# Banded attention with routed feed-forward: output products of two steps joined, low parts and projections moved

**Profiler page.** How to read it: one execution, slowest core, us unless ns; L and a number is a source line. 1 busy time by engine, 2 the same in 40 slices (tenths; PEclk the granted TensorE clock), 3 DMA queues, 4 the chain that set the end, 5 groups by cost and what they waited for, 6 DMA issues and landing times.

```text
span 236.3 us, 5380 instructions
## 1 busy us (share of the span) xinstructions
PE 218.7 (93%) x1743; PEld 156.9 (66%) x1743; DVE 166.4 (70%) x424; ACT 172.2 (73%) x438; POOL 139.0 (59%) x186
## 2 busy tenths in 40 slices
PE   7689998898999799999999999998999999999973
PEld 7335774565666466776899999985677666675522
DVE  7887876798868987476777766765865776763403
ACT  8656477698777558777877877777787787788851
POOL 6699059543498889345055545565545957884550
PEclk9999999999999999999999999999999999999998
DMA  6999500861323936670011100106932110104101
GB/s 199 309 210 222 144 19 3 124 69 45 98 65 76 131 91 224 181 144 16 0 36 36 36 33 33 44 33 188 165 76 56 28 46 4 44 6 134 46 0 47
DMA packets 31513, 20.44 MB, mean 86 GB/s; under 512 B 13072, under 2 KB 28560, under 8 KB 31488
## 3 DMA queue, kind: packets, MB, share of 16 engines
q1 hardware_dynamic: 29728, 17.43, 32.5%
q0 software_dynamic: 1248, 2.57, 3.6%
q10 hardware_dynamic: 512, 0.13, 0.3%
HBM read 9.74 MB, written 5.13 MB: 63 GB/s over the span
## 4 chain that ended last, share of the span: by engine, by line
PE 69%; DVE 8%; ACT 6%; POOL 4%; DMA 4%; issue 4%; SPq 3%; ACTq 0%; DVEq 0%; POOLq 0%
PE ps L564 15%; PE ps L580 14%; PE ps L541 11%; PE ps L650 9%; PE ps L638 9%; SPq L417 3%; ACT probs L1145 3%; DMA qst<-mT 3%; PE ps L499 2%; PE ps L716 1%; PE ps L503 1%; POOL rstd L1376 1%; PE ps L617 1%; PE ps L656 1%; PE ps L515 1%
## 5 line engine op out<-in xcount | busy, mean ns | idle before, releaser
L1145 ACT ACTIVATE probs<-ps 128x256 f32<-128x256 f32 (+1 forms) x256 | 98.4, 445 | 36.0 <-PE ps L564 33.9
L814 DVE TENSOR_REDUCE mneg<-ps 128x1 f32<-128x320 f32 (+1 forms) x192 | 91.3, 528 | 29.3 <-PE ps L541 28.4
L564 PE MATMUL ps<-qst,kst 97*128 97x256 f32 (+1 forms) x256 | 87.7, 361 | 1.5 <-DMA qst<-mT 0.7
L564 PEld LDWEIGHTS ps<-qst,kst 97*128 97x128 f32 x256 | 47.2, 189 | 36.6 <-ACT probs L1145 20.6
L541 PE MATMUL ps<-kst,qst 96*128 96x320 f32 (+2 forms) x256 | 63.5, 299 | 1.8 <-DVE qst L996 0.8
L1343 POOL TENSOR_SCALAR_AFFINE_SELECT probs<-probs 128x512 f32<-128x512 f32 x48 | 31.3, 652 | 37.0 <-ACT probs L1145 36.4
L541 PEld LDWEIGHTS ps<-kst,qst 96*128 96x128 f32 x256 | 44.7, 190 | 6.7 <-DVE mneg L814 2.3
L580 PE MATMUL ps<-probs,vp 128*32 128x256 f32 (+1 forms) x512 | 47.3, 444 | 0.7 <-POOL probs L1349 0.5
L1349 POOL TENSOR_SCALAR_AFFINE_SELECT probs<-probs 128x512 f32<-128x512 f32 x48 | 31.2, 650 | 18.1 <-ACT probs L1145 18.1
L1354 POOL DMA_INDIRECT f_dram<-ysb,dest x23 | 22.5, 977 | 25.4 <-DVE ysb L925 25.4
L638 PE MATMUL ps<-zT,pool_ws 128*128 (+1 forms) x184 | 24.5, 276 | 0.3 <-ACT khl L1200 0.3
(11 more groups left out here) (144 smaller groups left out, 244.9 us busy)
## 6 DMA issues: line engine op xcount, KB each, us to landing
wall<-in_w_ffn_dram SPq DMA_DIRECT2D x8, 514.0 KB, 7.7
qst<-qhl SPq DMA_DIRECT2D x84, 32.0 KB
kst<-khl SPq DMA_DIRECT2D x9, 256.0 KB, 5.7
xn<-in_x_dram SPq DMA_DIRECT2D x8, 256.0 KB, 2.8
z_dram<-pool_ws SPq DMA_DIRECT2D x1, 1483.5 KB, 17.1
pool_ws<-z_dram SPq DMA_DIRECT2D x1, 1483.5 KB, 7.6
zrow<-f_dram SPq DMA_DIRECT2D x4, 256.0 KB, 3.5
wall<-in_b_dram SPq DMA_DIRECT2D x1, 512.0 KB, 3.7
```

The source lines that it names most:

```text
L564: nc.tensor.matmul(ps[:, st_bank(n), 0:P * (hi - lo)], kst[0:97, b % 2, g, P * kt:P * (kt + 1)], qst[0:97, u % QRING, P // QB * lo:P // QB ...
L814: nc.vector.tensor_reduce(dst, src, AX.X, ALU.max, negate=True).then_inc(s_max, 1)
L1145: nc.scalar.activation(probs[:, t % RING, j, 0:P * (hi - lo)], ps[:, st_bank(n), 0:P * (hi - lo)], ACT.Exp, scale=SCALE).then_inc(exp_done, 1)
```

**Old kernel.**

| | before |
|---|---|
| median of 3 runs | 237.95 us (237.95 to 238.57) |
| the profiled execution | 238.06 us, span 236.3 us |
| TensorE matmul busy | 218.7 us, 93% |
| ScalarE busy | 172.2 us, 73% |
| VectorE busy | 166.4 us, 70% |
| GpSimd busy | 139.0 us, 59% |
| score products (L564) | 256, busy 87.7 us |
| maxima products (L541) | 256, busy 63.5 us |
| output products (L580) | 512 passes, busy 47.3 us |

**Reference program.**

```python
xn = layernorm(x)                                   # x: 4 x 512 x 128
q, k, v = heads(Wq), heads(Wk), heads(Wv)           # of xn; 16 heads of 8
attn = einsum('bhqd,bhkd->bhqk', q, k) * SCALE
attn = softmax(where(abs(i - j) <= 128, attn, -inf))
s = (attn @ v).reshape(B, S, 128) @ Wo.T
# each token: the expert e of 8 with the largest affinity
h = relu(layernorm(xn, ln_g[e], ln_b[e]) @ w1[e].T + b1[e])   # 128 -> 512
y = xn + h @ w2[e].T + b2[e]
f = alpha * y + (1 - alpha) * xn                    # alpha = sigmoid(affinity)
out = x + s * silu(f)
```

**Patch.**

`weighted` no longer runs once a step for step t - 2 but in every second step, for steps t - 3 and t - 2 together. The exponentials' buffer has four slots in place of three, one for each key tile, in its own width. VectorE makes the low part of a projection behind the first maximum of the step, not ahead of it. Projections, value products, turns, the second unit's turned maxima and the expert tables move to other steps.

```diff
-    RING = 3
+    RING = QT
...
-    VALUES_AT = (6, 26, 38)
+    KEYS_AT = (3, 14, 33)
+    QUERIES_AT = (5, 18, 35)
+    VALUES_AT = (8, 26, 38)
+    O_TURN_AT = (11, 20, 27, 34, 43, 51, 59)
...
-    TABLES_AT = 17
+    TABLES_AT = 22
...
-            if t == maxima_known(v):
+            if t == maxima_known(v) + (v == 2):
                 tasks.append((t, "max_t", v))
-        if t == 3 or g == 0 and 1 <= b < B - 1 and kt == b - 1:
-            tasks.append((t, "k_proj", b + 1))
-        if t == 4 or g == 0 and 1 <= b < B - 1 and kt == 2:
-            tasks.append((t, "q_proj", b + 1))
+        if t in KEYS_AT:
+            tasks.append((t, "k_proj", KEYS_AT.index(t) + 1))
+        if t in QUERIES_AT:
+            tasks.append((t, "q_proj", QUERIES_AT.index(t) + 1))
...
-        if kt == 3 and u % 2 == 0 and 2 <= u < UNITS:
-            tasks.append((t, "o_turn", u // 2 - 1))
+        if t in O_TURN_AT:
+            tasks.append((t, "o_turn", O_TURN_AT.index(t)))
...
-        probs = sb("probs", [P, RING, 4, 3 * P])
+        probs = sb("probs", [P, 4 * sum(P * (q_tiles(kt)[1] - q_tiles(kt)[0]) for kt in range(QT))])
...
+        def probs_of(t):
+            width = [P * (hi - lo) for lo, hi in map(q_tiles, range(QT))]
+            kt = t % QT
+            o = 4 * sum(width[:kt])
+            return probs[:, o:o + 4 * width[kt]].rearrange("p (j q) -> p j q", j=4)
...
-                if LAG <= t < STEPS + LAG and not FFN_AT <= t < FFN_AT + LAG:
+                if t % 2 and t > LAG and t != FFN_AT + 1:
+                    weighted(t - LAG - 1)
                     weighted(t - LAG)
...
-                if t >= 1:
-                    for kind, arg in tasks_at(t - 1):
+                done_before = tasks_at(t - 1) if t >= 1 else []
+                for kind, arg in done_before:
+                    if kind not in ("q_proj", "k_proj"):
                         task(kind, arg)
                 if t == FFN_AT:
                     feed_forward()
                 if t < MAX_STEPS:
                     for n in range(first_item(t), first_item(t + 1)):
                         maxima(n)
+                        for kind, arg in done_before:
+                            if n == first_item(t) and kind in ("q_proj", "k_proj"):
+                                task(kind, arg)
```

More of the change, by code:

```diff
@@ L580, in weighted @@
                     mm = nc.tensor.matmul(ps[32 * j:32 * j + 32, PV, P * lo:P * hi],
-                                          lhs_v(b, kt, g, j), probs[:, t % RING, j, 0:P * (hi - lo)],
+                                          lhs_v(b, kt, g, j), probs_of(t)[:, j, :],
                                           start=(kt == 0 and g % 2 == 0),
@@ L1144, in exponentials @@
                     act.wait_ge(pv_done, t - RING + 1)
-                nc.scalar.activation(probs[:, t % RING, j, 0:P * (hi - lo)], ps[:, st_bank(n), 0:P * (hi - lo)],
+                nc.scalar.activation(probs_of(t)[:, j, :], ps[:, st_bank(n), 0:P * (hi - lo)],
                                      ACT.Exp, scale=SCALE).then_inc(exp_done, 1)
@@ L1341, in mask @@
                 if kt > 0:
-                    v = probs[:, t % RING, :, 0:P]
+                    v = probs_of(t)[:, :, 0:P]
                     last = nc.gpsimd.affine_select(out=v, in_=v, compare_op=ALU.is_ge, fill=0.0, base=0,
@@ L1347, in mask @@
                 if kt < QT - 1:
-                    v = probs[:, t % RING, :, w - P:w]
+                    v = probs_of(t)[:, :, w - P:w]
                     nc.gpsimd.affine_select(out=v, in_=v, compare_op=ALU.is_ge, fill=0.0, base=0,
```

**Outcome.** The kernel now needs 1.7% more time.

The change made the kernel slower: a median of 242.89 us (four runs: 241.53, 241.75, 244.04 and 247.0) against 238.26 us for the kernel before in the same comparison. The ratio is 1.0169, with a 95% interval of 1.0088 to 1.0251. All ratios here leave out executions more than 1.5% above the fastest of the same kernel, and the profiled execution of the changed kernel, 247.0 us with a span of 245.3 us, is one of these: TensorE's granted clock was down for longer in it than in the other three (mean 0.979 against 0.984 to 0.993), so its slow stretches weigh more than in the median.

A forecast was written before the change was run, and what follows sets the result against it. Away from start and tail, TensorE was taken to bound the kernel. From 237.95 us, joined pairs -7.0, low parts -2.5, late query copies +2.0 and stalls +3.0 gave 233.4 us; predicted 233.5 us, between 229.0 and 238.2 us.

The forecast's parts named there:

- Gain of a joined pair: Output products of two steps back to back: 0.13 us between halves plus 0.19 us, 0.32 us in 22 pairs, 7.0 us saved.
- The second term of 0.19 us: At each joined pair, one slow first score behind an output product is saved: 0.37 - 0.18 = 0.19 us.
- Stalls of the bursts: Two steps without a product between leave ScalarE and VectorE less time to catch up: 0.13 us per pair, about 3 us lost.
- Late query copies: Second batch's query projection moves from step 4 to 5; step 9's maxima wait for its copies: about 2 us lost.
- Low parts behind the first maximum: Most of TensorE's waits for low parts come back: 1.6 us at projections, about as much at other tasks, say 2.5 us.
- The way to the other side: Slower kernel: bursts stall 0.45 us in each of 22 pairs, late query copies cost 3 us, about 241 us; chance slower 0.14.

**Why the prediction was wrong.**

The main cause of the slowdown is that three tasks whose results leave TensorE by copies were moved one step later: the query projections of steps 4 and 34 and the turned maxima of the second unit. With these three put back (and one turn that had taken step 34) and everything else of the change kept, the ratio to the kernel before fell from 1.0169 (1.0088 to 1.0251) to 1.0019 (0.9978 to 1.0061). The joined products, which were to pay for all, gained nearly nothing where they were undisturbed, so nothing stood against that loss. Two parts of the forecast failed, then: the gain, and the price of the late copies. Without the copies its terms make 237.95 - 7.0 - 2.5 + 3.0 = 231.5 us, 2.7% faster; the kernel with the three tasks put back came out even.

- **Gain of a joined pair (the output products of two steps run back to back): predicted 0.32 us gross, 0.19 us after stalls, in 22 pairs; measured 0.04 us.** This step of the sum failed. Steps 42 to 62, with ten pairs, took 232.90 - 192.22 = 40.68 us in the trace of the changed kernel against 223.90 - 182.42 = 41.48 us before. Of these 0.80 us only 0.27 us came in the seven pairs up to step 56, which the sum had counted (30.36 against 30.63 us), 0.04 us each; the other 0.53 us came in the three pairs from step 56 to 62, where no maxima are left and the sum had put the gain at nothing. The saving between the two products was right: they took 1.21 us together, not 0.57 + 0.78 us. The second term of 0.19 us, one slow first score less, did not appear. The chain of waits of the changed kernel over steps 30 and 31:

```profile
111.65 1.22 PE ps L589 x16
112.86 0.37 PE ps L573
...
114.04 0.54 PE ps L573 x2
...
115.69 1.21 PE ps L589 x16
```

  The chain of the kernel before over the same seam:

```profile
108.25 0.21 PE ps L564
...
109.03 0.32 PE ps L564
```

  Where no product stands between two steps, the last score of one and the first of the next took 0.54 us together; before, with a product between them, they took 0.21 and 0.32 us. The eight scores with their maxima took 115.69 - 112.86 = 2.83 us against 1.40 + 1.29 = 2.69 us before. TensorE's weight load at that seam waited for ScalarE, as the timeline of the changed kernel shows:

```profile
114.20 0.19 PEld L573 LDWEIGHTS ps<-qst,kst 97*128 97x128 f32 x1 [0.19 <-ACT probs L1159]
```

  So at this seam the time saved at the products went into waiting for exponentials: ScalarE ran eight of them without a pause from 113.28 to 116.12 us, and only three banks lie between it and TensorE. This is read from one place of one trace; no run here had more banks.

- **Stalls of the bursts (eight scores in a row feed rings of three banks): predicted 0.13 us a pair.** Where nothing else disturbs, the size was about right: with the 0.19 us gone from the gross gain, 0.13 - 0.04 = 0.09 us a pair went this way, 0.14 us in steps 30 and 31. Where low parts fall into a step that has lost its product it is worse, and that was not in the sum: the joined products alone, with all tasks in their old steps, made the kernel slower by 2.11% (1.015 to 1.0272), and TensorE waited there 3.9 us in four waits for maxima, 1.67 us of it at once behind a low part. With the other moved tasks and the new place of the low parts, and the three late tasks put back, these waits are down to 0.2 us, one of 1.1 us for a low part itself has come, and the whole comes out even. Which of those other changes repaired it no run separates.

- **Late query copies: predicted 2 us, once.** The mechanism was right, and the size was too small in three ways. The first wait was 3.5 us where it had been 0.6. The projection of step 34, also one step later, was left out of the sum, and TensorE waited 2.3 us for its copies at step 40. And the clock was not thought of: around each wait it fell to 0.50. The pair of products behind the first wait took 2.29 us instead of 1.22:

```profile
60.39 2.29 PE ps L589 x16
```

  The two places together made the profiled run 5.41 + 3.76 = 9.17 us longer. The prediction also read the path of the first set, 41.33 to 55.40 us in the kernel before, as all copies. Its first 3.6 us, up to the first issue at 44.94 us, are the projection and its high and low parts, and in the changed kernel these took 4.0 us (43.75 to 47.79 us), after a start 2.4 us later. With the tasks moved but no product joined, the same two waits (5.0 us) and the slow clock were there and the kernel took 246.99 us.

- **The maxima row moved from step 5 to 6: not priced.** In the full change its wait hardly shows (0.59 us at step 8, ahead of the longer one). With only the query projections put back it came forth at 1.65 us, and the kernel stayed at 1.011 (1.0042 to 1.0179). In that trace steps 8 to 62 took 172.12 us, as good as before (171.87 us; 180.81 us in the full change), so the loss behind step 8 went with the query projections, and what the row costs lies ahead of step 8. Because the interval of 1.0042 to 1.0179 overlaps both others, how the loss divides between queries and row is not settled by the times; that the three together are the loss is.

- **Low parts behind the first maximum: predicted a gain of 2.5 us.** Not shown. 1.6 us of it were to come from TensorE's waits for low parts at the projections. With the three late tasks put back and the low parts behind the maximum they were 1.2 us, and just as much with the products joined alone and the low parts ahead; this line stands in both traces:

```profile
PE ps L508 <- DVE khl L812: 1.2, 2, 0.7
```

  In the three kernels with the query projections a step later these waits are gone, wherever the low parts lie. So it is that move that removed them, the same that made the copies late. With the low parts ahead again the changed kernel took 245.7 us, ratio 1.0272 (1.02 to 1.0343), an interval that overlaps with the one of the change.

- **The way to the other side.** The prediction named late query copies and bursts as the way to a slower kernel, with 241 us. The copies were it, and the median was 242.89 us. With a chance of 0.14 on it and a range that ended at 238.2 us, too much trust was put into a gain per pair that was taken from the length of instructions, without asking who would feed them.

The exact share of the slow clock in the median stays open. The mean granted clock differs from run to run (0.979 to 0.993 in the four), and no run here kept the waits and held the clock up. The two waits alone, 5.7 us in the profiled run where the kernel before waited 0.6 us, are more than the loss by the ratio (0.0169 x 238.26 = 4.0 us, an estimate), so the median could be slower without any slow clock.

**What to carry to other kernels.**

Before a task is moved, follow its result to where it is needed: here twelve small copies, issued over 8 us, hung behind each query projection, and the kernel before had no slack at the end of the first set, where it already waited 0.6 us. A saving between instructions of the busiest engine counts only if the engines around it keep up; here a burst of twice the length turned most of the saving into new waits. And the two waits of 2.27 and 3.47 us on TensorE cost the profiled run more than themselves, because the clock around them was granted at half.

**What the runs showed of the hardware that was not expected.**

After a wait of 2.27 us on TensorE the clock was at 0.50 for part of the next 5 us. In the kernel with the tasks moved but no product joined, behind a wait of 2.57 us, it stayed at 0.50 from 60 to 68 us, in four stretches in which TensorE was busy for 2.00 of 2.00 us each. Waits of one length did not do the same each time: behind 1.76 us at the first score the clock was at 0.51 from 32 to 34 us in the kernel with the three tasks put back, and behind 1.70 us at the same score it stayed at 1.00 in the kernel before with the longer buffer alone. The first score, ahead of all changed instructions, started anywhere from 29.16 to 31.31 us in the eight traces; how much of that is the copy of the first maxima row, which TensorE waited for there by up to 1.76 us, is not shown.
